# Two fused layers (attention, gated multi-scale EMA) on eight Trainium2 cores: a new order of the pieces on every engine, and a far sum that waits for both batches

## The chip, the cores and the metric

The kernel runs on the 8 cores of one Trainium2 chip. The 32 batches are split, 4 to a core; the cores do the same work on other data and don't exchange anything. The metric is the device time in microseconds of the slowest core.

## What is computed

x has the shape (32, 256, 256): batch, position, channel. Cut to what matters:

```python
# layer 1: attention of x (with a bias row by the batch's stage) on one side tensor
q = x + braak_embed[stage][..., None]
x = x + softmax(q @ side.T) @ side

# layer 2
ctx   = causal_ema(x, tau_ctx)
gated = x * sigmoid([x, ctx] @ Wg.T + bg)
h1    = gelu(x @ Wn1.T + bn1)
mod   = 0.5 + sigmoid(h1 @ Wn2.T + bn2)             # 32 modulators for each position
traces = [causal_ema(gated * mod[..., d], tau[d]) for d in range(32)]
temporal = sum_d traces[d] * softmax(blend, 0)[d]
gate = sigmoid(temporal @ Wtemp.T + btemp)
soma = gelu(x @ Wsoma.T + bsoma)
out  = (soma * gate) @ Wout.T
x = x + layernorm(out) * gamma + beta
```

causal_ema is the recurrence h = alpha*h + b along the 256 positions, with an alpha of its own for each of the 32 taus.

## The kernel before

A core takes its 4 batches as 2 pairs; N = 512 columns are the 2 x 256 positions of a pair. There are three stages, and the code names what belongs to them `first` (s = -1), `second` (s = 0), `last` (s = 1) and `final` (s = 2): `first` brings pair 0 through the attention, the context and the gates; `second` does the EMA products of pair 0 beside the attention of pair 1; `last` the EMA products of pair 1 beside the output of pair 0; `final` the output of pair 1.

The EMA is done without a recurrence, in chunks of CH = 16 positions. Inside a chunk, PE multiplies the modulators with a table of weighted powers for each distance j (`near_unit`, L928, and `near_rows`, L942), DVE multiplies this with the gated input (L1439, L1459), and POOL adds the product to `acc` (`add`, L450, `add_rows`, L460); DVE adds the first two distances itself (`add_own`, L1467 and L1476). PE has two banks for these products and so may be two ahead of DVE, and DVE may be RING = 5 products ahead of POOL. Across chunks, PE makes states (`states`, L1037), DVE weighs them (`weigh_states`, L1554), and PE spreads them over the positions (`far_rows`, L1077 to L1087, one call for each batch, into recP). `sum_far_rows(b)` on DVE (L1483) adds batch b of recP to `acc`. After it come `temporal_rows` (L1001), a tanh on ACT (L679), `gate_rows` (L1490), `output_rows` (L1011), squares (L687), the root on POOL (L499, L501), and `scale` and `finish` (L1497, L1507).

The attention: `first_bias` (L851) takes the bias row by a one-hot column, which DVE makes from the stages (`one_hot`, L1307 to L1309) once stages and embedding have landed; `first_queries` (L1322) forms the queries, `scores` (L960) the products, `least` (L1517), `exps` (L634), `turn_prob` (L900), `prob_high` (L655) and `prob_low` (L1528) lead to `attend` (L889 to L891). An fp32 value is split there into a high and a low half, and a product takes three matmuls. `residual` (L1543) forms x2. The second pair's bias goes through DRAM: DVE copies the rows (`keep_bias_rows`, L1328), SP stores them (L334) and loads them in every partition (L284), and POOL makes the queries (L427). `spin` (L862) is a matmul of zeros whose result nobody reads.

Setup work stands among this. The powers table for the near products is made in a high half on ACT (`near_high`, L603) and a low half on DVE (`near_low`, L1409, j < 8) or POOL (`near_powers`, L392, and `near_low`, L401, j >= 8). DVE copies powers in `far_rows` (L1389 to L1392), halves three bias columns in `halved_columns` (L1296) and splits the modulator weights in `mods_weights` (L1373 to L1377). POOL has `gate_weights` (L408), `keys_low` (L433) and `weights_low` (L417 to L421).

What sets the order: each of the five engines has one list of calls written out by hand at the end of its block, and an engine works through its list in order. Each call waits for semaphores (`wait_ge`, `need`). All loads and stores are issued by SP, in one queue.

```python
def sum_far_rows(b):
    need(dve, near_pool, NADD * (1 if s == PAIRS - 1 else b + 2))
    need(dve, far_ps, (s - 1) * 2 + b + 1)
    v = acc[:, pa, :, of(b)]
    dve.tensor_tensor(v, recP[:, :, of(b)], v, ALU.add).then_inc(sum_dv, 1)
```

## Time and profile before

| | |
|---|---|
| device time, median of 3 runs | 118.96 us |
| lowest and highest run | 118.16 and 119.47 us |
| profiled execution, span of its slowest core (core 1) | 121.3 us |
| spans of all cores in it | 111.9 to 121.3 us |
| profiled execution's own time beyond the span | not shown |
| PE busy on core 1 | 104.5 us (86%) |
| DVE | 89.7 us (74%) |
| POOL | 70.5 us (58%) |
| ACT | 51.4 us (42%) |
| bytes moved by DMA on core 1 | 7.42 MB |

The profile follows one execution. PE is the matmul engine, PEld its weight load, DVE the vector engine, ACT the scalar engine, POOL is GpSimd, and SPq is the queue that issues DMAs. A row of the timeline has the start and the duration in us, the engine, the line of the kernel, the operation with output and inputs, how many instructions are merged, and in brackets the idle time before with what ended it. The clock is the TensorE clock that was granted, as a share of the full 2.4 GHz.

### The profile page before, as it was taken

To read this page: it belongs to the slowest core of one execution; us is meant where nothing else is said; L and a number is where in the kernel's file an instruction comes from. 1 tells how busy PE (TensorE), PEld (TensorE's weight loads), DVE (VectorE), ACT (ScalarE), POOL (GpSimd) and SP (SyncE) were. 2 spreads that over 40 slices of the span, in tenths; PEclk is the share of its full clock that TensorE was granted. 3 is DMA by queue.
4 is the path that set the end of the run, shared out by engine and by line. 5 is a ranking of instruction groups with operands and counts; after the bars stand their busy time and mean duration, and the time that the engine had idled before them with its cause. 6 is when DMAs were issued, how large, how long until landed. Compare 5 with 4: busy or idle time off the path is not lost.

```text
span 121.3 us, 1740 instructions; the slowest of 8 cores (111.9 to 121.3 us)
## 1 busy us (share of the span) xinstructions
PE 104.5 (86%) x531; PEld 87.5 (72%) x531; DVE 89.7 (74%) x190; ACT 51.4 (42%) x125; POOL 70.5 (58%) x80
## 2 busy tenths in 40 slices
PE   6677970999369999999899999999999999999920
PEld 2316640998157999787579999988888999988800
DVE  1558699869998957999997985884668944535871
ACT  4009999306688846339176620002303320024420
POOL 4000391399999500298769875875881686349240
PEclk9999988578875888888888888888888888888887
DMA  0999696966400000000000000000000000002042
GB/s 3 204 279 285 192 182 93 260 229 189 165 0 0 0 0 0 0 0 5 0 0 0 0 3 5 0 0 0 3 0 0 0 5 0 0 0 86 0 169 91
DMA packets 3052, 7.42 MB, mean 61 GB/s; under 512 B 730, under 2 KB 868, under 8 KB 3044
## 3 DMA queue, kind: packets, MB, share of 16 engines
q1 hardware_dynamic: 3044, 7.33, 22.5%
q8 instruction: 4, 0.07, 0.2%
q14 instruction: 4, 0.03, 0.1%
HBM read 6.27 MB, written 1.05 MB: 60 GB/s over the span
## 4 chain that ended last, share of the span: by engine, by line
PE 67%; DVE 16%; DMA 6%; issue 3%; ACT 2%; SPq 1%; POOLq 1%; DVEq 0%; POOL 0%; ACTq 0%
PE nearP L942 7%; DMA kT<-in_f_chn 6%; PE tailP L1128 5%; PE recP L1037 4%; PE nearP L928 4%; PE attP L1011 4%; PE tailP L1001 4%; PE attP L1001 4%; PE tailP L1011 3%; PE attP L960 3%; PE recP L900 3%; PE recP L1082 3%; DVE early L1389 3%; DVE near L1409 3%; PE attP L889 2%
## 5 line engine op out<-in xcount | busy, mean ns | idle before, releaser
L460 POOL TENSOR_TENSOR acc<-acc,prod 128x416 f32<-128x416 f32 (+12 forms) x26 | 16.6, 638 | 11.3 <-DVE prod L1459 5.4
L1459 DVE TENSOR_TENSOR prod<-nearP,gT 128x480 f32<-128x480 f32 (+14 forms) x30 | 11.9, 421 | 10.9 <-PE nearP L942 10.8
L450 POOL TENSOR_TENSOR acc<-acc,prod 128x832 f32<-128x832 f32 (+12 forms) x13 | 14.7, 1132 | 3.6 <-DVE prod L1439 2.4
L942 PE MATMUL nearP<-ms,near 128*128 128x128 f32 (+4 forms) x64 | 13.2, 330 | 0.2 <-DVE prod L1459 0.2
L1439 DVE TENSOR_TENSOR prod<-nearP,gT 128x448 f32<-128x448 f32 (+11 forms) x22 | 10.6, 515 | 2.2 <-PE nearP L928 2.1
L942 PEld LDWEIGHTS nearP<-ms,near 128*128 128x128 f32 x64 | 10.9, 222 | 1.4 <-DVE prod L1459 0.5
L401 POOL TENSOR_TENSOR near<-Hw,near 128x512 fp32r<-128x512 f32 x4 | 5.1, 1288 | 10.2 <-ACT near L603 10.2
L1037 PE MATMUL recP<-gn,lv 128*128 128x256 f32 x32 | 9.9, 444 | 0.2 <-DVE Hw L1554 0.2
L928 PE MATMUL nearP<-ms,near 128*128 128x256 f32 (+4 forms) x32 | 9.5, 383 | 0.2 <-DVE prod L1439 0.2
L408 POOL TENSOR_TENSOR prod<-prod 128x512 f32<-128x512 f32 x1 | 1.3, 1264 | 12.2 <-DMA prod<-in_weights 12.2
L679 ACT ACTIVATE attP<-attP,cols 128x256 f32<-128x256 f32 x4 | 1.6, 446 | 15.9 <-PE attP L1001 15.9
L490 POOL TENSOR_TENSOR lv<-mN,leave 128x512 f32<-128x512 f32 x4 | 6.9, 1724 | 1.5 <-ACT mN L743 1.5
L1037 PEld LDWEIGHTS recP<-gn,lv 128*128 128x128 f32 x32 | 6.5, 222 | 1.3 <-issue 0.6
L603 ACT ACTIVATE near<-wrep,evenless 128x256 fp32r<-128x256 f32 x16 | 7.1, 503 | 0.0
L862 PE MATMUL tailP<-still 128*128 128x512 bf16 x17 | 6.3, 511 | 1.0 <-DVE still L1300 1.0
L928 PEld LDWEIGHTS nearP<-ms,near 128*128 128x128 f32 x32 | 6.0, 219 | 1.4 <-issue 1.1
L687 ACT ACTIVATE prob<-attP 128x256 f32<-128x256 f32 x4 | 1.5, 380 | 11.3 <-PE attP L1011 11.3
L889 PE MATMUL attP<-knh,probTh 128*128 128x256 f32 x8 | 3.1, 392 | 3.5 <-DVE probTl L1528 3.5
L1409 DVE SCALAR_TENSOR_TENSOR near<-wrep,y,near 128x256 fp32r<-128x256 f32 x8 | 5.6, 734 | 0.0
L889 PEld LDWEIGHTS attP<-knh,probTh 128*128 128x128 f32 x8 | 2.4, 298 | 4.1 <-DVE probTl L1528 4.1
L1554 DVE TENSOR_TENSOR Hw<-recP,wrep 128x512 f32<-128x512 f32 x8 | 5.4, 680 | 0.0
L1583 DVE TENSOR_TENSOR_SCAN attP<-alphaX,attP 128x256 f32<-128x256 f32 x8 | 5.1, 677 | 0.0
(186 smaller groups left out, 316.8 us busy)
## 6 DMA issues: line engine op xcount, KB each, us to landing
xT<-in_x_chn SPq DMA_DIRECT2D x2, 512.0 KB, 4.4
kT<-in_f_chn SPq DMA_DIRECT2D x2, 512.0 KB, 8.3
kn<-in_f_pos SPq DMA_DIRECT2D x2, 512.0 KB, 8.7
xn<-in_x_pos SPq DMA_DIRECT2D x2, 512.0 KB, 7.4
out<-y SPq DMA_DIRECT2D x4, 256.0 KB, 2.1
prod<-in_weights SPq DMA_DIRECT2D x1, 640.0 KB, 10.1
last_weights<-in_weights SPq DMA_DIRECT2D x1, 512.0 KB, 6.2
bias<-bias_rows SPq DMA_DIRECT2D x1, 256.0 KB, 8.5
```

Of the source, the lines that this page charges most:

```text
L450: pool.tensor_tensor(d, d, src, ALU.add).then_inc(near_pool, 1)
L460: pool.tensor_tensor(d, d, src, ALU.add).then_inc(near_pool, 1)
L603: act.activation(near[:, j, :], wrep[:, :], ACT.Copy, scale=evenless[:, j:j + 1]).then_inc(c_nearhi, 1)
L889: pe.matmul(dst, l[0], r[0], start=first, stop=False)
L928: ins = pe.matmul(p[:, at:at + CHN * k], near[:, j, t * P:(t + 1) * P], ms[:, pr, :].rearrange("p (c k) -> p c k", k=CH)[:, :, 0:k], start ...
L942: ins = pe.matmul(p[:, t * n:(t + 1) * n], near[:, j, t * P:(t + 1) * P], ms[:, pr, of(b)].rearrange("p (c k) -> p c k", k=CH)[:, :, 0:k], ...
L1001: ins = pe.matmul(tail[:, b, e * S:(e + 1) * S], WtF[:, k, e * P:(e + 1) * P], acc[:, pa, k, of(b)], start=(k == 0), stop=(k == CT - 1))
L1011: ins = pe.matmul(tail[:, b, t * D:(t + 1) * D], soma[:, pa, k, at], WoF[:, k, :], start=(k == 0), stop=(k == CT - 1))
L1037: ins = pe.matmul(recP[:, i % 2, (m % 2) * D:(m % 2 + 1) * D], lv[:, b * ST + m * REP // CS, at:at + REP, :].rearrange("p c n -> p (c n)") ...
L1409: dve.scalar_tensor_tensor(out=near[:, j, :], in0=wrep[:, :], scalar=powers[:, j:j + 1], in1=near[:, j, :].bitcast(F32), op0=ALU.mult, op1 ...
L1439: dve.tensor_tensor(dst, src, gv, ALU.mult).then_inc(near_dv, 1)
L1459: dve.tensor_tensor(dst, src, gv, ALU.mult).then_inc(near_dv, 1)
```

## The change

The lists of calls of all engines are put in another order. No call is added or taken away, and none is changed, but for one wait: the sum of batch b's far part waits until the far products of both batches of the stage are there.

```diff
@@ def sum_far_rows(b)
-                    need(dve, far_ps, (s - 1) * 2 + b + 1)
+                    need(dve, far_ps, s * 2)
@@ @block.sync
-            load_stages()
             load_columns()
             load_xT(0)
-            load_blend()
             load_kT(0)
             load_kn(0)
+            load_xn(0)
+            load_rows()
+            load_stages()
+            load_blend()
+            store_bias()
+            load_mods_weights()
             load_weights(0)
-            load_xn(0)
-            store_bias()
@@ @block.gpsimd
-            gate_weights()
             keys_low(0)
             near_powers(8)
+            near_powers(10)
+            gate_weights()
             first.next_queries()
...
@@ @block.gpsimd
-            second.leaving(0)
             second.add(12)
             second.add(13)
             second.add(14)
             second.add(15)
+            second.leaving(0)
...
@@ @block.tensor, end of the list
-            last.output_rows(0)
+            last.output_rows(1)
             last.near_rows(1, 8)
...
             last.near_rows(1, 13)
-            last.output_rows(1)
             last.near_rows(1, 14)
```

SP, from the start of the program, before. stI are the stages, gn holds the embedding at first, cols the columns, xT, kT, kn and xn the pair's inputs, prod the blend table (128x64) and the first weights.

```order
L306 DMA stI<-in_stage 128x4
L308 DMA gn<-in_embed 6x256
L312 DMA cols<-in_columns 128x10
L279 DMA xT<-in_x_chn 128x1024
L316 DMA prod<-in_blend 128x64
L290 DMA kT<-in_f_chn 128x1024
L296 DMA kn<-in_f_pos 128x1024
L320 DMA prod<-in_weights 128x1280
L302 DMA xn<-in_x_pos 128x1024
L334 DMA bias_rows<-gn 4x256
```

The same place in the changed kernel:

```order
L312 DMA cols<-in_columns 128x10
L279 DMA xT<-in_x_chn 128x1024
L290 DMA kT<-in_f_chn 128x1024
L296 DMA kn<-in_f_pos 128x1024
L302 DMA xn<-in_x_pos 128x1024
L328 DMA gamma_beta<-in_rows 128x512
L306 DMA stI<-in_stage 128x4
L308 DMA gn<-in_embed 6x256
L316 DMA prod<-in_blend 128x64
L334 DMA bias_rows<-gn 4x256
L324 DMA Wn<-in_wn 128x128
L320 DMA prod<-in_weights 128x1280
```

Stages, embedding and blend have moved behind the four input loads and the rows of gamma and beta; the first weights have moved behind the store of the bias rows.

DVE, from the last copy of far_rows to the first part of x2l, before. probTl is the low half of the turned probabilities, x2n the residual, Wn2h and Wn2l the modulator weights.

```order
L1392 COPY late<-y 32x128
L1409 SCALAR_TENSOR_TENSOR near<-wrep,y,near 128x256 x2
L1528 TENSOR_TENSOR probTl<-attP,probTh 128x512 x2
L1409 SCALAR_TENSOR_TENSOR near<-wrep,y,near 128x256 x2
L1523 RECIPROCAL rowinv<-rowsum 128x4
L1409 SCALAR_TENSOR_TENSOR near<-wrep,y,near 128x256 x3
L1345 COPY leave<-recP 128x256
L1543 SCALAR_TENSOR_TENSOR x2n<-attP,rowinv,xn 128x256 x4
L1409 SCALAR_TENSOR_TENSOR near<-wrep,y,near 128x256
L1517 TENSOR_REDUCE negmax<-recP 128x2
L1373 CAST Wn2h<-Wn 128x128
```

In the changed kernel, from the copy of leave to the same place:

```order
L1345 COPY leave<-recP 128x256
L1409 SCALAR_TENSOR_TENSOR near<-wrep,y,near 128x256
L1528 TENSOR_TENSOR probTl<-attP,probTh 128x512 x2
L1373 CAST Wn2h<-Wn 128x128
L1376 TENSOR_TENSOR Wn2l<-Wn,Wn2h 64x128
L1377 MEMSET Wn2l 64x128
L1409 SCALAR_TENSOR_TENSOR near<-wrep,y,near 128x256
L1543 SCALAR_TENSOR_TENSOR x2n<-attP,rowinv,xn 128x256 x2
L1296 TENSOR_SCALAR cols<-cols 128x2 x2
L1296 TENSOR_SCALAR cols<-cols 128x1
L1543 SCALAR_TENSOR_TENSOR x2n<-attP,rowinv,xn 128x256 x2
L1560 TENSOR_TENSOR x2l<-attP,x2h 128x512
```

Six of eight near rows have gone behind the residuals; the modulator weights have come ahead of them, and the three halved columns stand between the residuals of the two batches.

DVE, at the start of the last stage, before. acc is the running sum, L1459 the near products, L1476 the adds of DVE's own, L1483 the far sums.

```order
L1459 TENSOR_TENSOR acc<-nearP0,gT 128x2x256
L1459 TENSOR_TENSOR prod<-nearP1,gT 128x2x240
L1476 TENSOR_TENSOR acc<-acc,prod 128x2x16x15
L1459 TENSOR_TENSOR prod<-nearP0,gT 128x2x224
L1476 TENSOR_TENSOR acc<-acc,prod 128x2x16x14
L1459 TENSOR_TENSOR prod<-nearP1,gT 128x2x208
L1459 TENSOR_TENSOR prod<-nearP0,gT 128x2x192
L1483 TENSOR_TENSOR acc<-recP,acc 128x2x256 x2
```

In the changed kernel:

```order
L1459 TENSOR_TENSOR acc<-nearP0,gT 128x2x256
L1459 TENSOR_TENSOR prod<-nearP1,gT 128x2x240
L1476 TENSOR_TENSOR acc<-acc,prod 128x2x16x15
L1483 TENSOR_TENSOR acc<-recP,acc 128x2x256
L1459 TENSOR_TENSOR prod<-nearP0,gT 128x2x224
L1459 TENSOR_TENSOR prod<-nearP1,gT 128x2x208
L1476 TENSOR_TENSOR acc<-acc,prod 128x2x16x14
L1459 TENSOR_TENSOR prod<-nearP0,gT 128x2x192
L1483 TENSOR_TENSOR acc<-recP,acc 128x2x256
```

The far sum of batch 0 has moved ahead of three near products, and that of batch 1 stays behind them.

## Rows read from the trace of the kernel before

**Rows 1.** Spans and mean granted TensorE clock of cores 1 and 7

```profile
core 1: 121.3 us, clock 0.818
...
core 7: 117.6 us, clock 0.929
```

**Rows 2.** Windows, core 1: length; busy PE, PEld, DVE, ACT, POOL; clock, DMA, GB/s

```profile
60.00:75.00 15.00, 15.00 (x95) 13.63 (x95) 12.21 (x26) 7.01 (x14) 10.41 (x9) 0.81 0.00 1
```

**Rows 3.** Timeline, core 1, first 10 us: start, us, engine, line, operation

```profile
3.95 0.17 DVE L1307 CAST stF<-stI 128x4 f32<-128x4 int32 x1 [2.76 <-DMA gn<-in_embed]
...
4.63 2.08 PE L851 MATMUL attP<-gn,hot 128*128 128x256 f32 x4 [0.91 <-DVE hot L1309]
...
6.50 1.06 PE L862 MATMUL tailP<-still 128*128 128x512 bf16 x2
...
7.32 1.29 DVE L1322 TENSOR_TENSOR xT<-attP,xT 128x512 f32<-128x512 f32 x2 [1.37 <-DMA xT<-in_x_chn]
...
7.49 0.90 PE L857 MATMUL tailP<-gn,hot 128*4 128x256 f32 x2
...
9.91 3.69 PE L960 MATMUL attP<-kT,xT 128*128 128x256 f32 x16 [1.52 <-DMA kT<-in_f_chn]
```

**Rows 4.** Windows, core 1, while the first loads land

```profile
3.00:9.00 6.00, 4.48 (x10) 1.57 (x8) 3.43 (x16) 0.33 (x3) 0.00 (x0) 1.00 0.99 239
9.00:12.00 3.00, 2.09 (x10) 1.89 (x11) 2.46 (x19) 2.83 (x12) 0.00 (x0) 1.00 0.95 284
```

**Rows 5.** DMA issues, core 1: KB, us to landing

```profile
Wn<-in_wn SPq DMA_DIRECT2D x1, 64.0 KB, 8.4
```

**Rows 6.** Timeline, core 1, 14 to 29 us

```profile
14.58 3.17 DVE L1389 COPY early<-y 32x16 f32<-32x16 f32 x2
...
15.37 2.35 POOL L433 TENSOR_TENSOR knl<-kn,knh 128x1024 fp32r<-128x1024 f32 x1
...
21.37 0.42 PE L889 MATMUL attP<-knh,probTh 128*128 128x256 f32 x1 [3.54 <-DVE probTl L1528]
...
23.19 2.41 POOL L427 TENSOR_TENSOR xT<-bias,xT 128x1024 f32<-128x1024 f32 x1 [4.46 <-DMA bias<-bias_rows]
...
26.18 0.87 DVE L1543 SCALAR_TENSOR_TENSOR x2n<-attP,rowinv,xn 128x256 f32<-128x256 f32 x2 [1.11 <-PE attP L891]
...
26.97 2.36 POOL L419 TENSOR_TENSOR WL<-prod,WH 128x1024 fp32r<-128x1024 f32 x1
...
26.97 2.64 DVE L1409 SCALAR_TENSOR_TENSOR near<-wrep,y,near 128x256 fp32r<-128x256 f32 x1
```

**Rows 7.** Waits of PE, core 1: us in total, times, longest

```profile
PE recP L900 <- ACT prob L634: 3.2, 1, 3.2
```

**Rows 8.** Timeline, core 7, around 20 us

```profile
20.28 2.37 POOL L427 TENSOR_TENSOR xT<-bias,xT 128x1024 f32<-128x1024 f32 x1 [2.33 <-DMA bias<-bias_rows]
...
20.47 3.64 DVE L1409 SCALAR_TENSOR_TENSOR near<-wrep,y,near 128x256 fp32r<-128x256 f32 x2
```

**Rows 9.** Timeline, core 3: scores, first attend, residuals

```profile
9.14 5.71 PE L960 MATMUL attP<-kT,xT 128*128 128x256 f32 x16 [0.87 <-DMA kT<-in_f_chn]
...
20.98 0.39 PE L889 MATMUL attP<-knh,probTh 128*128 128x256 f32 x1 [2.26 <-DVE probTl L1528]
...
23.22 1.75 DVE L1543 SCALAR_TENSOR_TENSOR x2n<-attP,rowinv,xn 128x256 f32<-128x256 f32 x4
```

**Rows 10.** Timeline, first near product, core 1 and then core 7

```profile
47.08 0.70 PE L928 MATMUL nearP<-ms,near 128*128 128x512 f32 x2
...
50.91 0.67 PE L928 MATMUL nearP<-ms,near 128*128 128x512 f32 x2
```

**Rows 11.** Timeline, core 1: leaving, last far part, far sums

```profile
74.94 1.28 POOL L490 TENSOR_TENSOR lv<-mN,leave 128x512 f32<-128x512 f32 x1 [1.50 <-ACT mN L743]
...
76.91 0.42 PE L1087 MATMUL recP<-late,Hw 128*128 128x48 f32 x2
...
80.27 1.28 DVE L1483 TENSOR_TENSOR acc<-recP,acc 128x512 f32<-128x512 f32 x2
```

220 lines of the change are left out of this document (109 added, 111 removed).

## The prediction

> **What bounds the kernel now.** I read the spans of the cores first. The profiled execution's slowest core is core 1 with 121.3 us at a mean clock of 0.818, and core 7 has 117.6 us at 0.929 [rows 1]. The times of the runs have a median of 118.96 us, 2.3 us under that slowest span. Core 7 is the slowest core whose clock is 1.00 after its first 44 us, so I make the sum twice, on core 1 (the execution's own time) and on core 7, and take the second to the median: 118.96 - 117.6 = 1.36 us is what lies around core 7's span. The execution's own time beyond its span is not shown.
>
> Then the stretches: from 60 to 75 us PE is busy for 15.00 of 15.00 us [rows 2]. An order cannot shorten that part much. So the profile falls in two: a front that ends where PE starts the first near product of the second stage (47.08 us on core 1, 50.91 on core 7 [rows 10]) and a rest that PE fills. The rest is 121.3 - 47.1 = 74.2 us on core 1 and 117.6 - 50.9 = 66.7 on core 7.
>
> In the front the timeline shows a chain. The embedding lands at 3.95 us, PE makes the bias at 4.63, the scores start at 9.91 behind kT and take 3.69, and the first attend starts only at 21.37, after 3.54 us of idle PE; the last residual ends at 27.05 [rows 3, 6]. Later PE waits 3.2 us more for the softmax of the second pair [rows 7].
>
> **The change, part by part.** The instructions are the same ones; only orders differ and one wait is stricter. It has four parts that carry numbers.
>
> *SP's order.* Stages and embedding go behind four loads of 512 KB and one of 256 KB, 2.36 MB with the columns. What the trace shows of a queue with work in front: the 64 KB of Wn took 8.4 us from issue to landing [rows 5], with loads of the second pair ahead of it. Core 1 moves 239 GB/s from 3 to 9 us and 284 from 9 to 12 [rows 4], 1.43 + 0.85 = 2.28 MB by 12.0. The first big load is now issued second and not fourth, about one us earlier. So the embedding lands between 11.3 and 12.3 us; I take 12.0, against 3.95. The bounds of this wait: 1.5 us (if small loads do not queue, with five more issues of about 0.4 in front) and 9 us.
>
> The Trainium skill (DMA: Bandwidth & Descriptors, Queues, rings and completion order) says that each DMA engine consumes a queue's descriptors in ring order; by it the small load lands behind the 2.36 MB, and the Wn row agrees.
>
> *PE's and DVE's start.* From the embedding to the hot column was 0.6 us. PE then does the bias (4.63 to 6.71), the bias rows (0.90) and five spins (two took 1.06, start to start 0.43) before the scores: 12.6 + 2.1 + 0.9 + 5 x 0.43 = 17.8. DVE has hot, decays, powers and the blend's maximum before the queries (1.29 for two [rows 3]), and ends them at about 16.2, so PE is later. Scores start at 17.8 against 9.91: 7.9 us later; they end at 21.5 (core 3 took 5.71 for them [rows 9], that would be 23.5).
>
> *From the scores to the last residual.* Part of the delay is absorbed. On core 1 there were 7.8 us from the last score (13.6) to the attend; DVE stood in two copies for 3.17 us while POOL worked on knl [rows 6]. On core 3 it took 6.3 us (14.7 to 20.98 [rows 9]). The copies of far_rows are now done while the scores still run, so I take 6.3: the attend starts at 27.8, 6.4 late. It lasted 5.7 us with the residual on core 1, 4.0 on core 3 (20.98 to 24.97). What is new here is DVE's queue: Wn2h, Wn2l, one near row and the three halved columns stand ahead of or between the residuals. Before, halved_columns ran in the free time at 9 us. POOL is full at the same time (queries 2.41, the largest piece of weights_low 2.36 us [rows 6]). What such a meeting costs, the trace shows twice: one near row took 2.64 us where weights_low ran, though two residuals of the same size that read PSUM took 0.87 together [rows 6], and on core 7 two near rows took 3.64 us beside the 2.37 us of queries [rows 8]. Six such instructions stand there. The cost is 1.0 us if none meets POOL (their own durations) and about 8 if each waits out an operation of POOL. I take 3.5 us, nearer the core 1 row: one 2.2 us wait and one of 1.3. Sum: 27.8 + 4.0 + 3.5 = 35.3 for the last residual against 27.05: 8.2 us late on core 1.
>
> The Trainium skill (SBUF — State Buffer, Who interferes with whom) states the rule: copies, casts and tensor_scalar of SBUF data and instructions with two SBUF inputs exclude GpSimd for a whole instruction, those with one SBUF input do not. The trace agrees: the residuals, which read PSUM, took 0.44 each although POOL was working. By it all six of the moved instructions can be caught; that is the 8 us end.
>
> *From the last residual to the first near product.* It took 47.08 - 27.05 = 20.0 us on core 1 [rows 6, 10]. The idle 3.2 us [rows 7] have other work in them now, since hidden stands ahead of turn_prob; but the second pair's first scores (1.9 us), which used to run before the last residual, now follow turn_x2. 20.0 - 3.2 + 1.9 = 18.7, and 0.3 for the later context gives 19.0. First near product: 35.3 + 19.0 = 54.3; 7.2 us later than core 1 had it and 3.4 later than core 7.
>
> *The rest.* The far sum of batch 0 now waits for far_rows of both batches and stands two products earlier in DVE's queue. Behind it stand all the products, and PE may run two ahead. In the trace PE ends the second far part at 77.3, the two sums ran from 80.27 [rows 11]; its new place in the queue is reached at about 77.4. So this wait costs 0.1; if POOL's last adds of the stage are late, up to 1. They should be earlier, as leaving(0) is moved behind them (1.28 us and 1.50 of wait). Output_rows moves off the end; the last two products and the sums then have less cover: 0.3 to 0.5 us. On a core at full clock PE has about 2 us of idle between 44 and 90, the most that better orders can take. Net I take -0.8 +0.4 = -0.4, from -2 to +2.
>
> **Sum.** On core 7: 54.3 + 66.7 - 0.4 = 120.6, with 1.36 around it 121.96, so 121.9 us, 2.5% over the median. On core 1 the same gives 54.3 + 74.2 - 0.4 = 128.1 for its 121.3. All cores wait for the same volume of loads, so the differences between cores in the front should become small.
>
> **Rivals.**
> *Faster, by full cover.* The attend began at 21 us on cores whose scores ended at 13.6 and 14.7, so DVE and not the scores set it; with far_rows and near rows out of the way the way to the attend may shrink to 5.2 us, the six instructions may slip between POOL's, and the full-speed attend takes 3. Last residual 21.5 + 5.2 + 4.0 = 30.7, then 18.5 = 49.2, rest -1.5: 49.2 + 65.2 + 1.36 = 115.8 us. For it: 4 us of blocked copies are removed. Against it: POOL is as full as before. A variant is that small loads do not queue: then the start is 1.5 us late at most and the time 115 to 117. Against it: the Wn row. Together 0.22.
> *No change.* Core 7 sets the time now because the queries on POOL blocked its near rows (3.64 and more). If the moved work costs 1 us only, the last residual is at 32.8, near product at 51.5, rest -0.7: 118.9 us. 0.17.
> *Slower still.* Each of the three halved columns and of Wn2h, Wn2l waits out one operation of POOL: last residual at 39, near product 58, 125.7 us. 0.16, and it decides from the second blocked column on.
> *The stricter wait is what costs.* DVE stands in the far sum for the whole of far_rows (2.3 us), and PE stalls when two products are ahead. 1 to 2 us on top of the front. For it: all products stand behind. Against it: PE needs 2.3 us for that far part in any case. 0.05, inside the slower cases.
>
> **How the numbers follow.** The forecast has 0.40. The time is that of the forecast, 121.9. The range reaches from the full cover to each column blocked: 115.8 to 126. About 1% is what a measurement of this kernel can tell from no change. Slower by over 1% (above 120.15): the forecast, the two slow rivals: 0.61. Within 1%: 0.17. Faster: 0.22.
>
> **What would show it.** Right, if in the changed kernel's timeline the embedding lands at 11 to 12.5 us, the scores start near 17.8, the attend near 27.8, and halved_columns (L1296) take over 1 us between two residuals; and if the first near product is at 52 to 57 us. The steps are wrong if the embedding lands before 8 us (small loads do not queue), if the attend starts before 25, or if the rest is shorter than 65 us on a core at full clock. Most of the forecast hangs on the landing of the embedding.

## The result and the profile after

The changed kernel took 126.64 us (median of 5 runs, 126.43 to 127.38) and the kernel before, beside it, 118.74 us. The ratio is 1.072, with a 95% interval of 1.064 to 1.079. The forecast was slower by 2.5%, 121.9 us with a range up to 126.0. So the direction was right, and the size was outside the range.

In every execution a core's mean granted TensorE clock is either 0.91 to 0.99 or about 0.79 to 0.85 (0.89 in a few), nearly always the same on cores 0 and 1, 2 and 3, 4 and 5, 6 and 7, and a core at the lower clock needs 5 to 10 us more. I call a core full if its mean clock is above 0.9 and compare the spans of full cores beside the times. Around the slowest span lie 1.8 us (1.7 to 1.9) in all runs.

The spans of the changed kernel's profiled execution, with the mean clock, answer to [rows 1]:

```profile
core 0: 120.3 us, clock 0.991
core 1: 121.1 us, clock 0.992
...
core 7: 124.7 us, clock 0.965
```

No core was at the lower clock here. All 40 full cores of these five runs had a median span of 122.9 us; those of the kernel before, on the five chips of the experiments, had 112.9 to 113.2. So core for core the change costs nearly 10 us. Before, part of that was covered by cores 0 and 1 being at 0.81.

The front of the changed kernel on core 7, its slowest, in the timeline (start, duration, engine, line; in brackets the idle time and what ended it). It answers to [rows 3, 6, 8 to 10]:

```profile
12.54 0.17 DVE L1307 CAST stF<-stI 128x4 f32<-128x4 int32 x1 [11.34 <-DMA gn<-in_embed]
...
17.61 3.62 PE L960 MATMUL attP<-kT,xT 128*128 128x256 f32 x16
...
25.78 0.39 PE L889 MATMUL attP<-knh,probTh 128*128 128x256 f32 x1 [0.91 <-DVE probTl L1528]
...
27.09 0.48 DVE L1409 SCALAR_TENSOR_TENSOR near<-wrep,y,near 128x256 fp32r<-128x256 f32 x1
...
28.41 0.29 DVE L1296 TENSOR_SCALAR cols<-cols 128x2 f32<-128x2 f32 x3
28.94 0.88 DVE L1543 SCALAR_TENSOR_TENSOR x2n<-attP,rowinv,xn 128x256 f32<-128x256 f32 x2 [0.24 <-PE attP L891]
...
31.77 2.35 POOL L427 TENSOR_TENSOR xT<-bias,xT 128x1024 f32<-128x1024 f32 x1 [5.36 <-DMA bias<-bias_rows]
...
34.25 2.04 PE L960 MATMUL recP<-kT,xT 128*128 128x256 f32 x4 [3.29 <-POOL xT L427]
...
47.21 3.72 DVE L1409 SCALAR_TENSOR_TENSOR near<-wrep,y,near 128x256 fp32r<-128x256 f32 x4
...
47.82 1.40 POOL L419 TENSOR_TENSOR WL<-prod,WH 128x512 fp32r<-128x512 f32 x1 [5.11 <-ACT WH L611]
...
50.85 1.65 DVE L1543 SCALAR_TENSOR_TENSOR x2n<-recP,rowinv,xn 128x256 f32<-128x256 f32 x4
52.53 0.69 DVE L1567 SCALAR_TENSOR_TENSOR ms<-attP,ms 64x512 fp32r<-64x512 f32 x1
...
53.28 0.73 PE L928 MATMUL nearP<-ms,near 128*128 128x512 f32 x2 [1.62 <-DVE ms L1567]
```

The reader is to see a chain of late things: the embedding at 12.54 (3.95 on core 1 before [rows 3]), the bias of the second pair, which POOL waits 5.36 us for, PE waiting 3.29 for that, and at its end four near rows and four residuals on DVE ahead of the small ms that the first near product needs. The bias load is issued behind the first weights and the second pair's xT, and 10.0 us passed from its issue to its landing; its row among the DMA issues, with that of Wn, which now goes ahead of the weights [rows 5]:

```profile
bias<-bias_rows SPq DMA_DIRECT2D x1, 256.0 KB, 10.0
Wn<-in_wn SPq DMA_DIRECT2D x1, 64.0 KB, 1.9
```

The end of the changed kernel on the same core:

```profile
84.66 0.68 DVE L1483 TENSOR_TENSOR acc<-recP,acc 128x512 f32<-128x512 f32 x1
...
100.00 2.37 POOL L475 TENSOR_TENSOR x2b<-x2n,gamma_beta 128x1024 f32<-128x1024 f32 x1
102.33 1.01 POOL L460 TENSOR_TENSOR acc<-acc,prod 128x416 f32<-128x416 f32 x1
...
112.44 0.27 POOL L460 TENSOR_TENSOR acc<-acc,prod 128x32 f32<-128x32 f32 x1 [0.17 <-POOL acc L460]
...
112.74 0.69 DVE L1483 TENSOR_TENSOR acc<-recP,acc 128x512 f32<-128x512 f32 x1 [1.75 <-POOL acc L460]
...
113.49 1.99 PE L1001 MATMUL tailP<-acc,last_weights 128*128 128x256 f32 x8 [1.29 <-DVE acc L1483]
```

The sum at 84.66, which has the new wait, stands idle for nothing. The last sum waits 1.75 us for POOL's adds, and PE 1.29 us for the sum: the root and x2b, from 98.61 to 102.33 us, had been put ahead of these 13 adds.

### The profile page after: what moved, and what is told of

It reads as the page before. It is cut to its first block, busy times and chain, and to the rows that moved or that the text cites. A ratio compares the mean times of both kernels' runs of the same rounds, so it can differ in the third digit from the quotient of the medians.

```text
span 124.7 us, 1741 instructions; the slowest of 8 cores (120.3 to 124.7 us)
## 1 busy us (share of the span) xinstructions
PE 93.8 (75%) x531; PEld 76.6 (61%) x531; DVE 85.4 (68%) x190; ACT 50.9 (41%) x125; POOL 71.3 (57%) x80
## 4 chain that ended last, share of the span: by engine, by line
PE 39%; DVE 18%; DMA 14%; POOL 14%; issue 7%; SPq 3%; POOLq 1%; ACT 1%; DVEq 0%; ACTq 0%
POOL acc L460 9%; DMA bias<-bias_rows 8%; DMA gn<-in_embed 6%; PE nearP L928 5%; PE recP L960 4%; DVE near L1409 4%; PE tailP L1011 3%; PE attP L960 3%; PE tailP L1128 2%; PE nearP L942 2%; DVE attP L1583 2%; POOL xT L427 2%; POOL x2b L475 2%; PE attP L851 2%; PE tailP L1001 2%
## 5 line engine op out<-in xcount | busy, mean ns | idle before, releaser
L460 POOL TENSOR_TENSOR acc<-acc,prod 128x416 f32<-128x416 f32 (+12 forms) x26 | 16.9, 650 | 6.7 <-POOL acc L460 3.2
L1459 DVE TENSOR_TENSOR prod<-nearP,gT 128x480 f32<-128x480 f32 (+14 forms) x30 | 11.8, 419 | 7.0 <-PE nearP L942 6.5
L433 POOL TENSOR_TENSOR knl<-kn,knh 128x1024 fp32r<-128x1024 f32 x2 | 4.7, 2363 | 18.7 <-DVE evenless L1383 18.7
L942 PE MATMUL nearP<-ms,near 128*128 128x128 f32 (+4 forms) x64 | 11.9, 303 | 0.6 <-DVE prod L1459 0.5
L851 PE MATMUL attP<-gn,hot 128*128 128x256 f32 x4 | 2.1, 674 | 11.6 <-DVE hot L1309 11.6
L942 PEld LDWEIGHTS nearP<-ms,near 128*128 128x128 f32 x64 | 9.2, 190 | 2.2 <-DVE prod L1459 1.5
L928 PE MATMUL nearP<-ms,near 128*128 128x256 f32 (+4 forms) x32 | 9.2, 365 | 1.8 <-DVE ms L1567 1.6
L851 PEld LDWEIGHTS attP<-gn,hot 128*128 128x128 f32 x4 | 1.2, 325 | 12.3 <-DVE hot L1309 12.1
L1037 PE MATMUL recP<-gn,lv 128*128 128x256 f32 x32 | 8.1, 384 | 0.8 <-ACT gn L641 0.8
L1307 DVE CAST stF<-stI 128x4 f32<-128x4 int32 x1 | 0.2, 170 | 11.3 <-DMA gn<-in_embed 11.3
L960 PE MATMUL recP<-kT,xT 128*128 128x256 f32 x16 | 5.4, 498 | 3.3 <-POOL xT L427 3.3
L928 PEld LDWEIGHTS nearP<-ms,near 128*128 128x128 f32 x32 | 5.5, 198 | 3.6 <-DVE ms L1567 1.8
L1409 DVE SCALAR_TENSOR_TENSOR near<-wrep,y,near 128x256 fp32r<-128x256 f32 x8 | 6.8, 894 | 0.0
L960 PEld LDWEIGHTS recP<-kT,xT 128*128 128x128 f32 x16 | 4.0, 260 | 4.3 <-POOL xT L427 3.5
L419 POOL TENSOR_TENSOR WL<-prod,WH 128x1024 fp32r<-128x1024 f32 (+1 forms) x2 | 3.7, 1867 | 5.1 <-ACT WH L611 5.1
```

What stands on the lines that cost most here:

```text
L460: pool.tensor_tensor(d, d, src, ALU.add).then_inc(near_pool, 1)
L851: ins = pe.matmul(attP[:, 1, b * S:(b + 1) * S], hot[:, b:b + 1].to_broadcast([P, P]), emb, start=True, stop=True)
L928: ins = pe.matmul(p[:, at:at + CHN * k], near[:, j, t * P:(t + 1) * P], ms[:, pr, :].rearrange("p (c k) -> p c k", k=CH)[:, :, 0:k], start ...
L942: ins = pe.matmul(p[:, t * n:(t + 1) * n], near[:, j, t * P:(t + 1) * P], ms[:, pr, of(b)].rearrange("p (c k) -> p c k", k=CH)[:, :, 0:k], ...
L960: ins = pe.matmul(scoreP[:, b, t * S:(t + 1) * S], qT[:, k, b, t * P:(t + 1) * P], kT[:, k, b, :], start=(k == 0), stop=(k == CT - 1))
L1037: ins = pe.matmul(recP[:, i % 2, (m % 2) * D:(m % 2 + 1) * D], lv[:, b * ST + m * REP // CS, at:at + REP, :].rearrange("p c n -> p (c n)") ...
```

## The experiments

Eighteen kernels ran, two of them the changed kernel again, on five chips (a1 to a4 on one, b1 to b4 on the next and so on), each time with runs of the kernel before on the same chip. The table is made from the core spans of all their runs. "Full" is the median span of the full cores with their number, "low clock" how many cores were at the lower clock, "time" the median of the runs.

| kernel | full, us | low clock | time, us | before on the same chip, us |
|---|---|---|---|---|
| changed kernel, first measurement | 122.9 (40) | 0 of 40 | 126.64 | 118.74 |
| a1_old_loads | 120.4 (20) | 28 of 48 | 129.32 | 122.05; full 113.0 |
| a2_pool_end | none | 32 of 32 | 131.79 | the same |
| a3_new_front | none | 32 of 32 | 131.01 | the same |
| a4_new_rest | 115.5 (28) | 4 of 32 | 120.93 | the same |
| b1_after_again | none | 32 of 32 | 131.44 | 117.96; full 112.9 |
| b2_small_first | 114.6 (26) | 22 of 48 | 123.35 | the same |
| b3_old_loads_cast_later | 116.4 (28) | 20 of 48 | 125.17 | the same |
| b4_before_pool_tail | 122.1 (25) | 7 of 32 | 129.28 | the same |
| c1_front_new_rest_old | 112.5 (15) | 17 of 32 | 122.78 | 119.63; full 113.2 |
| c2_far_wait_alone | 113.6 (74) | 14 of 88 | 122.00 | the same |
| c3_new_rest_pool_back | 114.8 (30) | 2 of 32 | 120.75 | the same |
| c4_stages_first | 121.3 (30) | 2 of 32 | 125.44 | the same |
| d1_after_once_more | 121.4 (10) | 30 of 40 | 131.84 | 118.71; full 113.1 |
| d2_stages_first_blend_max_late | 117.0 (30) | 18 of 48 | 126.34 | the same |
| d3_front_new_pe_old | 114.6 (80) | 0 of 80 | 118.72 | the same |
| d4_c1_blend_max_late | 111.7 (20) | 28 of 48 | 122.18 | the same |
| f1_pe_old_to_attend | 111.5 (42) | 6 of 48 | 116.47 | 119.94; full 113.2 |
| f2_pe_old_blend_max_late | 113.6 (88) | 8 of 96 | 119.23 | the same |

A second measure is used below, since it hardly differs between full cores of a kernel: the rest, from the start of the first near product (L928) to the end of the last output product (L1011). It was 61.2 to 61.3 us on all six full cores of the kernel before, and 63.5 to 63.6 on six cores of the changed one (64.4 on core 2 and 65.8 on core 7, below).

### Front and rest apart

**a1_old_loads** gives SP's list back, all else changed.

```diff
 @block.sync
+            load_stages()
             load_columns()
             load_xT(0)
+            load_blend()
...
-            load_stages()
-            load_blend()
...
-            load_mods_weights()
```

> The changed kernel with SP's list of before; all else as changed. Theory 1 (the late embedding starts everything late, 12.5 against 4 us): embedding at about 4 us, scores at about 10, first near product 3 to 6 us earlier than in the changed kernel (53.3 on its core 7), time 121 to 123.5 us. Rival (the loads are not what costs, the orders of DVE and POOL are): the start is earlier but the first near product stays within 1 us of 53, time over 125.5.

The embedding landed at 3.3 to 4.3 us and the scores started at 9.2 to 11.4, but the full cores were only 2.5 us shorter (120.4). The first near product came at 47.4 to 48.7 us on three of the full cores, as the theory had it, and at 52.4 to 52.6 on the other three, as the rival had it. Part of the cause stands in DVE's timeline on core 5:

```profile
28.49 1.20 DVE L1373 CAST Wn2h<-Wn 128x128 fp32r<-128x128 f32 x1 [8.26 <-DMA Wn<-in_wn]
```

SP's old order brings Wn last, and the changed DVE list has its cast ahead of both residuals. The two lists fit each other only.

**a2_pool_end** puts two calls of POOL back in the changed kernel, **a3_new_front** has the front of the changed kernel and the rest of before, **a4_new_rest** the reverse, each with the far wait of its rest.

```diff
 @block.gpsimd, a2_pool_end
-            last.inverse_root(0)
-            second.residual_beta()
             last.add_rows(1, 3)
...
             last.add_rows(1, 15)
+            last.inverse_root(0)
             last.inverse_root(1)
+            second.residual_beta()
```

> The changed kernel with last.inverse_root(0) and second.residual_beta back behind the last add_rows on POOL. Theory (the 3.8 us of root and residual in front of batch 1's adds make POOL the last to finish, the second far sum late by 1.3 us and PE's near products by more): the PE wait before temporal_rows(1) goes, time 1.3 to 3.5 us less: 123.1 to 125.3. Rival (POOL's lateness at the end only mirrors PE's late arrival): within 0.6 us of 126.6.

```diff
 a3_new_front: SP as changed; PE, DVE, ACT and POOL as changed up to the start of the second stage's near products, from there as before
-                    need(dve, far_ps, s * 2)
+                    need(dve, far_ps, (s - 1) * 2 + b + 1)
 a4_new_rest: SP as before; the other engines as before up to that point, from there as changed, with the new wait
```

> The new order up to the first near product on every engine (and SP's whole new list), the old order behind it, with the old wait. The rest of before took 66.7 us on a core at full clock, the changed one's 71.4. If the rest's order alone makes that difference, the time is 4 to 5 us under the changed kernel: 121.5 to 123. Rival (the rest is long because of what the front leaves behind, cold PE and late POOL work): over 125.

> The old order up to the first near product on every engine (and SP's whole old list), the new order behind it, with the new wait. Theory (both halves cost, 3 to 4 us in front, 4 to 5 in the rest): 122.5 to 124 us against 118.7. Rival (all of it is the front's): within 1 us of 118.7.

All cores of the first two ran at the lower clock, so they decide nothing on full cores; among themselves and beside b1_after_again (127.3 us at the lower clock, on another chip) they are the same, with 127.8 and 127.5. The rest took 69.8 us on every core of a2_pool_end and 69.8 of b1_after_again, so at this clock POOL's two calls cost nothing. a4_new_rest is clear: 115.5 against 113.0, so the new rest costs about 2.5 us, less than the 4 to 5 that I expected, and about three quarters of what the change costs stands in the front.

**b1_after_again** and **d1_after_once_more** are the changed kernel itself on two other chips.

> The changed kernel itself, unedited, as the control for the other three of this call. 126 to 127 us where no core is throttled (first measurement 126.64); 1.5 us of span between the slowest full-clock core and the time. Where a die is at a granted clock of 0.81 to 0.84, 130 to 132.

> The changed kernel itself, unedited, as the control for d2. Full-clock cores' spans 120 to 125, median 122.9 as in the first measurement; 126 to 127 us in a run in which no die is throttled.

There it took 131.4 and 131.8 us, 1.130 times before (1.122 to 1.138) in the first case, with all or most cores at the lower clock. The ten full cores of d1 had a median of 121.4, near the 122.9 of the first measurement.

### Which load is late

**b2_small_first** moves two small loads in the changed kernel.

```diff
 @block.sync
+            load_stages()
             load_columns()
             load_xT(0)
+            load_blend()
...
             load_rows()
-            load_stages()
-            load_blend()
             store_bias()
```

> The changed kernel with two small loads moved back on SP: the stage weights with the embedding first of all, the blend weights behind the first load of xT. Nothing else is moved. Theory: most of what SP's new order costs is the late embedding behind 2.36 MB; with it first the embedding lands at 3.5 to 4.5 us, the scores start at 10 to 13, but the weights of the near blend (Wn) still land early (13 to 17), so that DVE's cast of them, which stands ahead of the last residual, doesn't wait as it did under the old loads (8.3 us on core 5). Last residual 25 to 29 (29.1 to 33.8 changed), first near product 47 to 50; time 122 to 124, 3 to 4 below the control. Rival (it is the bias load and POOL's chain behind it that set the pace, whatever the embedding does): last residual moves, but the first near product stays at 51 or later, time within 1 us of the control.

The full cores fell from 122.9 to 114.6. That is 8.3 us, twice what I expected. The first near product started at 40.8 to 46.1 us on the eight cores, against 51.2 to 54.6 in the changed kernel. The late small loads are thus the whole cost of the front, and the new front without them is shorter than the old (45.2 to 50.9).

**b3_old_loads_cast_later** is a1_old_loads with the cast of Wn behind the residuals.

```diff
 @block.vector
-            mods_weights()
             near_low(1)
             first.residual(0)
             halved_columns()
             first.residual(1)
+            mods_weights()
```

> The changed kernel with SP's whole order of before, as in a1_old_loads, and one move more: on DVE the cast of the near blend's weights (mods_weights) stands behind the second residual instead of ahead of the first. Theory: in a1_old_loads the front lost 4 to 5 us because DVE waited for Wn (8.3 us on core 5) with both residuals behind it. So here the last residual comes at 24 to 27, the first near product at 45 to 49, 2 to 4 earlier than in a1_old_loads (47.4, 48.7, 52.5), and the full-clock cores' span falls from 120.4 to about 117 in the middle. Rival (POOL's new order of the weights' low halves in front of the keys and the bias, or the near rows that DVE now takes ahead of the second unit's residual, set the first near product): it stays within 1 us of a1_old_loads.

116.4 against a1's 120.4, and the last residual ended at 21.4 to 24.4 us against 28.1 to 33.5. The wait for Wn was what a1 lost; the theory held.

**c4_stages_first** brings only stages and embedding forward.

```diff
 @block.sync
+            load_stages()
             load_columns()
...
             load_rows()
-            load_stages()
             load_blend()
```

> The changed kernel with one load alone moved: the stage weights (2 KB and the embedding behind it) go first on SP, as before; the blend weights stay behind the 2.6 MB. Theory: the embedding is what the first scores wait for; it lands at 3.3 to 4.5, the scores start at 10 to 11, and of the 8.3 us that b2_small_first gave back (full-clock cores 122.9 to 114.6) at least 6 are this load's. Rival (POOL's gate weights, and the recurrent weights' low halves behind them in POOL's order, wait for the blend weights): the keys stay late, the near product comes at 46 or later on most cores, and less than 4 us are given back.

Only 1.6 us came back (121.3), so the theory fell, though not to the rival as worded: it is DVE that waits for the blend weights with the queries behind it. DVE and PE on core 7:

```profile
3.31 0.17 DVE L1307 CAST stF<-stI 128x4 f32<-128x4 int32 x1 [2.12 <-DMA gn<-in_embed]
...
15.37 0.22 DVE L1351 TENSOR_REDUCE blM<-prod 128x2 f32<-128x64 f32 x1 [9.81 <-DMA prod<-in_blend]
...
15.71 1.29 DVE L1322 TENSOR_TENSOR xT<-attP,xT 128x512 f32<-128x512 f32 x2
...
17.05 5.15 PE L960 MATMUL attP<-kT,xT 128*128 128x256 f32 x12 [8.32 <-DVE xT L1322]
```

The changed list has blend_max() (L1351) ahead of the two queries (L1322). With the embedding in time, the blend weights, 32 KB behind the same 2.36 MB, hold the same queries.

**d2_stages_first_blend_max_late** moves that call.

```diff
 @block.vector, on top of c4_stages_first
-            blend_max()
             first_queries(0)
             first_queries(1)
+            blend_max()
```

> The changed kernel with the stage weights first on SP, as in c4_stages_first, and one move more: on DVE blend_max(), which waits for the blend weights, stands behind the two queries, as before, instead of ahead of them. The blend weights' load stays late. Theory: in c4_stages_first DVE waited 9.4 to 9.8 us for the blend weights with both queries behind the waiting instruction (they ran at 15.2 and 15.7); with blend_max behind them the queries are ready at 8 to 11, when xT(0) is there, and the scores start at 10 to 11 in place of 14.6 to 17.1; first near product 46 to 50 (50.2 to 55.2); full-clock cores' median 116 to 118 (121.3). Rival (what comes late is POOL's gate weights and the low halves behind them, which wait for the same load, and the scores don't matter): the scores start early, the first near product stays within 1 us of c4_stages_first.

117.0 us against 121.3, in the range expected. On core 7 the queries ran early and the wait for the blend came behind them:

```profile
7.36 1.29 DVE L1322 TENSOR_TENSOR xT<-attP,xT 128x512 f32<-128x512 f32 x2 [1.95 <-DMA xT<-in_x_chn]
...
13.35 0.22 DVE L1351 TENSOR_REDUCE blM<-prod 128x2 f32<-128x64 f32 x1 [4.70 <-DMA prod<-in_blend]
```

So with the blend weights alone late, most of the cost stays (121.3 us against the 114.6 of b2_small_first), and moving one of the two loads shows almost nothing. That the late embedding alone would cost as much is argued from its landing at 12.1 to 14.6 us; the blend weights first with the embedding late was not run. The other 2.4 us to b2 must go to something that the blend weights still hold (DVE's next calls, POOL's gate weights); this was not taken apart.

### The rest

**c2_far_wait_alone** is the kernel before with the one new wait.

```diff
-                    need(dve, far_ps, (s - 1) * 2 + b + 1)
+                    need(dve, far_ps, s * 2)
```

> The kernel before with only the one line of the wait changed: a batch's far sum waits for both batches' far products. All orders are before's. Theory: the wait costs nothing or nearly so, since PE makes both batches' far products one behind the other and DVE has its own rows to add meanwhile; full-clock spans within 0.5 us of before in this call, near product to last output 61.3 to 61.9. Rival (in before's DVE order the near rows that PE waits for stand behind the first sum, so that each later sum moves them): near product to last output 62.3 or more.

Nothing: ratio 0.997 (0.986 to 1.008), and the rest took 61.2 to 61.3 us on all eight cores. On core 2 PE ended the far part long before DVE came to the sum:

```profile
73.46 0.37 PE L1087 MATMUL recP<-late,Hw 128*128 128x48 f32 x2
...
76.48 1.28 DVE L1483 TENSOR_TENSOR acc<-recP,acc 128x512 f32<-128x512 f32 x2
```

The reverse, the changed orders without the new wait, was not tried.

**c3_new_rest_pool_back** is a4_new_rest with the edit of a2_pool_end.

```diff
 @block.gpsimd, on top of a4_new_rest
-            last.inverse_root(0)
-            second.residual_beta()
             last.add_rows(1, 3)
...
+            last.inverse_root(0)
             last.inverse_root(1)
+            second.residual_beta()
```

> The front of before and the rest of the changed kernel, as in a4_new_rest, with POOL's last part as before: inverse_root(0) and residual_beta() behind the 13 adds of batch 1's rows. Theory: of the 2.2 to 2.5 us that the new rest costs, the part behind the last temporal product's first half (8.9 in place of 7.5, 1.4 us) is the wait of the far sum of batch 1 for POOL's adds, which end 3.7 us later for these two calls. It goes: near product to last output 62.0 to 62.5 (a4 63.8), median span of full-clock cores 114 to 114.8. Rival (it is DVE's and PE's order that makes the sum late, POOL's adds are only the last to be seen, or the second half's inverse root is then the late one): still 63.5 or more.

The rest took 62.4 to 62.5 us on seven cores (63.3 on core 6) against 63.7 to 63.8 on all eight of a4, and the full cores 114.8 against 115.5. On core 3 of a4_new_rest:

```profile
102.61 0.69 DVE L1483 TENSOR_TENSOR acc<-recP,acc 128x512 f32<-128x512 f32 x1 [1.73 <-POOL acc L460]
...
103.36 1.99 PE L1001 MATMUL tailP<-acc,last_weights 128*128 128x256 f32 x8 [1.27 <-DVE acc L1483]
```

and on core 3 of c3_new_rest_pool_back, where PE's 16 products are one piece:

```profile
101.95 3.94 PE L1001 MATMUL tailP<-acc,last_weights 128*128 128x256 f32 x16
...
103.15 0.69 DVE L1483 TENSOR_TENSOR acc<-recP,acc 128x512 f32<-128x512 f32 x1 [0.41 <-POOL acc L460]
```

So 1.35 us are shown to be those two calls on POOL. For the 1.2 left (62.4 against the 61.2 of before), a wait of PE from 47 to 110 us on this core is a lead:

```profile
PE attP L1066 <- DVE ctxl L1589: 1.4, 1, 1.4
```

On core 3 of the kernel before the same row says 0.6, so 0.8 us may lie there. The second hidden product stands earlier in the new list than its context is ready. This was read, and not tried by itself.

One more cost of the new rest falls on some cores only. `second.leaving(0)` now starts on POOL within 0.1 us of DVE's first add of the last stage. On cores 3 and 7 of the changed kernel:

```profile
82.61 0.66 DVE L1476 TENSOR_TENSOR acc<-acc,prod 128x480 f32<-128x480 f32 x1
82.61 1.81 POOL L490 TENSOR_TENSOR lv<-mN,leave 128x512 f32<-128x512 f32 x1
...
82.94 1.28 POOL L490 TENSOR_TENSOR lv<-mN,leave 128x512 f32<-128x512 f32 x1
82.96 1.78 DVE L1476 TENSOR_TENSOR acc<-acc,prod 128x480 f32<-128x480 f32 x1
```

On six cores leaving took 1.75 to 1.81 us and the add 0.66; on cores 2 and 7 leaving took its usual 1.28 and the add 1.8, as long as if it had waited for POOL. These are the two cores with a longer rest: core 2 has 64.4 us where the others have 63.5. Core 6 of c3_new_rest_pool_back, which shows the same 1.78 us add, has 63.3 where the others have 62.4. So this meeting costs 0.9 us where it goes against DVE.

**b4_before_pool_tail** makes the same two POOL moves in the kernel before.

```diff
 @block.gpsimd
             last.add_rows(0, 15)
+            last.inverse_root(0)
+            second.residual_beta()
             last.add_rows(1, 3)
...
-            last.inverse_root(0)
             last.inverse_root(1)
-            second.residual_beta()
```

> The kernel before, with its old wait, and two moves on POOL alone: the last unit's inverse_root(0) and the second unit's residual_beta() stand ahead of the 13 adds of batch 1's rows, as in the changed kernel, instead of behind. Theory: the adds of batch 1 then end some 2 to 3 us later, and the sum of the far rows of batch 1, which waits for the last of them, holds the last temporal product: full-clock cores' spans 1.0 to 2.0 us above the kernel before in this call. Rival (before's tail has slack enough on POOL, and only the changed order of DVE and PE around it takes it away): within 0.5 us.

I expected 1 to 2 us, and it cost 9 (122.1 against 112.9). POOL on core 3, and a near product of PE behind it:

```profile
88.27 0.27 POOL L460 TENSOR_TENSOR acc<-acc,prod 128x32 f32<-128x32 f32 x1 [0.17 <-POOL acc L460]
93.62 0.22 POOL L499 TENSOR_SCALAR var<-var 128x2 f32<-128x2 f32 x1 [5.08 <-ACT prob L687]
...
94.61 2.34 POOL L475 TENSOR_TENSOR x2b<-x2n,gamma_beta 128x1024 f32<-128x1024 f32 x1
96.90 1.01 POOL L460 TENSOR_TENSOR acc<-acc,prod 128x416 f32<-128x416 f32 x1
...
98.50 0.69 PE L942 MATMUL nearP<-ms,near 128*128 128x128 f32 x2 [3.53 <-DVE prod L1459]
```

The root waits for ACT's squares, these for output_rows(0), and in before's PE list that comes after near_rows(1, 7). POOL stands still for 5.08 us with 13 adds behind it, of which DVE may be five ahead. Then DVE stops, and with it PE. The changed kernel moves output_rows(0) and the squares forward too, so there it is only the 3.7 us of the two calls. I had priced the calls and not the wait that comes with them.

The wait is only about half of the 9 us. The rest (in the sense above) took 69.5 us on this core against 61.2 on core 3 of the kernel before. PE stood 4.2 us for near products, against 0.3 before; while it stood, its granted clock fell to 0.50, the 1.2 GHz level, and the remaining 4.4 us go with that. Windows of core 3 of b4_before_pool_tail and of the kernel before (length; busy PE, PEld, DVE, ACT, POOL; clock, DMA share, GB/s):

```profile
97.00:107.00 10.00, 8.06 (x30) 7.43 (x31) 3.84 (x9) 0.00 (x0) 7.60 (x11) 0.50 0.00 0
...
90.00:100.00 10.00, 10.00 (x70) 9.48 (x70) 5.54 (x15) 1.68 (x8) 7.22 (x12) 1.00 0.01 2
```

All eight profiled cores of b4 had such a fall at 94 to 104 us. That is why their mean clocks are 0.906 to 0.931, and three of the seven cores that the table counts as low (0.888 to 0.900) may be of the same kind.

### The new front with the old rest

**c1_front_new_rest_old** takes b2's front and before's rest.

```diff
 @block.sync
+            load_stages()
             load_columns()
             load_xT(0)
+            load_blend()
...
 all other engines: the changed list to the second stage's first near product, then the list of before, with before's far wait
```

> The version that the runs so far point to: the changed kernel's order of the front on every engine (to the second unit's first near product) with the stage weights first of all and the blend weights behind the first load of xT on SP, as in b2_small_first, and the order of the rest, with its old far wait, as before. Theory: the front with the small loads first reaches the near product at 41 to 46 (b2_small_first: 40.8 and 46.1; before 45.2 to 50.9), the old rest takes 61.3 from there to the last output product (three cores of before) where the new takes 63.5 (eleven cores), so full-clock cores have spans of 107 to 115, 110 to 112 in the middle, and a run with no die throttled 115 to 116, 1 to 2 below before. Rival (the old rest is in step only with the old front: the near rows that the new front leaves to POOL and ACT come late for it): 63 or more from the near product to the last output, and no run under before's.

**d4_c1_blend_max_late** adds blend_max() behind the queries, as in d2.

```diff
 @block.vector, on top of c1_front_new_rest_old
-            blend_max()
             first_queries(0)
             first_queries(1)
+            blend_max()
```

> c1_front_new_rest_old with blend_max() behind the two queries on DVE, as before. Theory: in the new front with small loads first DVE still waits 1.5 to 2.0 us for the blend weights ahead of the queries; that goes, the scores start 1 to 2 earlier, and the full-clock cores' median falls from 112.5 to 111 to 112. Rival (the queries wait for xT(0) anyway, which lands at 8 to 9 us): no difference within 0.5 us.

Core for core both came out near what was expected, 112.5 us (110 to 112) and 111.7 (111 to 112). In time both lost, 122.8 and 122.2, where I had expected 115 to 116 of c1 in a run with no core at the lower clock: 17 of 32 and 28 of 48 cores were at it, some in every run.

**d3_front_new_pe_old** is c1 with PE's whole list as before.

```diff
 @block.tensor
             spin(tailP[:, 1])
-            first_bias()
-            bias_rows()
             spin(tailP[:, 1])
...
+            first_bias()
+            spin(tailP[:, 1])
+            spin(tailP[:, 1])
+            bias_rows()
             first.scores(0)
             first.scores(1)
+            turn_wrep()
+            turn_leave()
...
```

> c1_front_new_rest_old with PE's whole list as before (the other engines' fronts and SP's as in c1). Theory: PE's new front puts its two small bias products ahead of most of the spins and has another order of scores, turns and hidden; DVE's and ACT's order of the front are made for it, so the old PE order costs the front 1 to 3 us: full-clock median 113 to 115 (c1 112.5). Rival (PE's new front is what leaves the clock low so often in c1, 17 of 32 cores against 14 of 104 of before): fewer than a quarter of the cores are throttled, and the median run falls below before's.

The full cores lost 2 us to c1 (114.6), as the theory had it, and none of 80 was at the lower clock, as the rival had it. The two effects cancel: the time equals that of before and is not below it, 0.999 (0.993 to 1.004).

**f1_pe_old_to_attend** keeps d4 and takes PE's list of before only up to first.attend(1): six spins, first_bias(), two spins, bias_rows(), scores, then both turns of the weights. Behind it stands the new order, without the one spin between the second scores.

```diff
 @block.tensor, against d4_c1_blend_max_late
             spin(tailP[:, 1])
-            first_bias()
-            bias_rows()
...
+            first_bias()
+            spin(tailP[:, 1])
+            spin(tailP[:, 1])
+            bias_rows()
             first.scores(0)
             first.scores(1)
+            turn_wrep()
+            turn_leave()
...
+            open_gates()
             first.attend(0)
...
             second.scores(0)
-            spin(tailP[:, 1])
             second.scores(1)
-            open_gates()
```

> d4_c1_blend_max_late with PE's list of before up to first.attend(1) (spins ahead of and between the bias products, both turns of the weights right behind the scores, open_gates ahead of attend) and the new order from there to the first near product. Theory: it is the start of PE's new list, with the bias products ahead of nearly all spins, that goes with the lower clock; so under a quarter of the cores are throttled, while the second scores still stand behind the turns of x2: full-clock median 111.5 to 113, median time 116 to 118, below before's. Rival (the order behind attend goes with it: PE works there without a gap): again about half of the cores throttled, median time 121 to 123.

**f2_pe_old_blend_max_late** is d3 with the same move of blend_max().

```diff
 @block.vector, on top of d3_front_new_pe_old
-            blend_max()
             first_queries(0)
             first_queries(1)
+            blend_max()
```

> d3_front_new_pe_old with blend_max() behind the two queries on DVE. Theory: as c1 to d4 (112.5 to 111.7), 0.5 to 1 us: full-clock median 113.5 to 114, no core throttled, median time 117.5 to 118.5, within 1% of before. Rival (in d3 the second scores, in PE's old order, wait for the bias and DVE's start doesn't matter): 114.6 again.

f1 has the full cores of d4 (111.5) and 6 of 48 at the lower clock. It took 116.47 us against 119.94, a ratio of 0.978 with an interval of 0.968 to 0.987. So it is below the kernel before, but whether by 2% or more these runs leave unclear: six of it, from 114.1 to 121.7 us, on one chip. The four without a core at the lower clock took 114.1 to 116.7 us, nine such runs of the kernel before 115.7 to 119.9. It did not run beside the changed kernel; core for core it is 10 us under it. f2 gained 1 us on d3's cores, as expected, and in time is where before is; 8 of its cores were at the lower clock, at 121 to 126 us, where I had expected none. Three cores of f1's profiled execution:

```profile
core 0: 110.5 us, clock 0.958
...
core 2: 114.9 us, clock 0.928
...
core 6: 108.7 us, clock 0.980
```

## Why the prediction missed

**The embedding and the start were nearly right.** It landed at 12.54 us on core 7 and at 12.1 to 14.6 on the eight cores (12.0 forecast; all but one lie above its range of 11.3 to 12.3), and the scores started at 17.61 on core 7 and at 16.9 to 20.1 (17.8). That small loads stand behind 2.36 MB, as I took from [rows 5], held; b2_small_first shows that this costs 8.3 us. The 12.54 agrees with the ring order that the Trainium skill states (DMA: Bandwidth & Descriptors, Queues, rings and completion order). What I had not seen is that the blend weights hold the queries too, through DVE's new order; the forecast didn't depend on it because both loads stand together in the new list.

**From the scores to the last residual** I had the attend at 27.8 and the residual's end at 35.3; they came at 25.8 and 29.8. The 3.5 us for DVE standing behind POOL did not occur: the three halved columns took 0.29 us in all (over 1 us was my sign of being right), the part of Wn2l 0.28. POOL was idle there, from 26.4 us until the late bias load let it start at 31.77. I had noted POOL "as full as before" without asking what its own input was waiting for. Where POOL did work, as at 47.21, DVE was slower: four near rows took 3.72 us, 0.93 each against the 0.48 of the one at 27.09. By the Trainium skill (SBUF — State Buffer, Who interferes with whom) a DVE instruction with two SBUF inputs contends with a GpSimd instruction that reads SBUF. Both rows agree: POOL had nothing to do at 27.09, and worked from 47.82 on.

**From the last residual to the first near product** I took 19.0 us; it was 23.5 on core 7 and 20.9 to 22.4 on the others. The rows show the excess in the waits for the bias: 3.29 us of PE and then the four near rows and residuals ahead of ms. With the small loads first it was 17.3 and 18.6 us on cores 7 and 6 of b2_small_first, so the term fits a front whose loads are in time, and the late second pair is what it lacked. This miss and the one before nearly cancel, which was luck: 53.28 measured for the first near product, 54.3 forecast. On the eight cores it was 51.2 to 54.6.

**The rest is the step that failed.** The text was "Net I take -0.8 +0.4 = -0.4, from -2 to +2", so 66.3 us behind the first near product on core 7. It was 124.7 - 53.3 = 71.4, an error of 5.1 us against a total error of 4.7. Its parts, against the 66.7 of before:

- +2.2 to 2.5 us by the new order itself, on every core, as a4_new_rest and the rest measure show. Of it 1.35 us are the root and x2b ahead of POOL's 13 adds (c3), which the prediction did not mention at all. It counted the shorter cover for the end on PE at 0.3 to 0.5 and never went down POOL's list behind leaving(0). The other 0.9 to 1.2 us, whose cause is open but for the lead above, stand where I had a gain of 0.8.
- 0.9 us on core 7 and core 2, where leaving(0), whose move I had down as a gain, started just ahead of DVE's add.
- 1.4 us on core 7 alone, right behind the first near product, where that core's clock fell. Windows of core 7 (length; busy PE, PEld, DVE, ACT, POOL; clock, DMA share, GB/s), changed kernel:

```profile
53.30:57.00 3.70, 3.62 (x10) 2.50 (x11) 2.44 (x4) 0.00 (x0) 0.77 (x1) 0.66 0.00 0
57.00:61.00 4.00, 3.90 (x19) 2.97 (x17) 3.41 (x5) 1.70 (x4) 1.59 (x1) 0.89 0.00 0
```

and the kernel before:

```profile
50.90:54.60 3.70, 3.34 (x17) 2.30 (x16) 3.54 (x6) 1.70 (x5) 0.00 (x0) 1.00 0.00 0
```

  PE ran 10 matmuls in 3.7 us at a mean of 0.66 (part of the stretch at the 1.2 GHz level) where it had run 17 at the 2.4 GHz level. Ahead of the fall PE had waited 1.62 us for ms and before that 1.23 for the context. Why it fell here is open: on core 3 the same waits were 2.4 and 2.3 us, and the clock there stayed at 1.00 from 54 to 60 us. The stretch from the first near product to the second hidden product was 14.0 us on core 7, 12.6 on other cores.

The little left is around the span: 1.8 us where I took 1.36 from a difference of a median and another execution's core. The second sum, 128.1 us for core 1, has its front from the same steps and its rest from a core at a mean clock of 0.818; the measured core 1 was at 0.992 and took 121.1.

**The stricter wait** was rightly priced at nothing (0.1 forecast; c2 shows 0 on its own, and in the changed kernel the sum at 84.66 did not idle on core 7 and the one on core 3 idled 0.16 us), though the sum stands three products earlier and not two.

The bounds were wrong in kind. I gave the rest -2 to +2 from what PE has to gain: it is busy without a gap from 60 to 75 us [rows 2]. That says nothing about what another engine's list can lose by a call that waits, nor about the clock. b4_before_pool_tail shows how far that can go: 9 us by two calls, about half of them by the clock.

## What to carry to other kernels

When a list is reordered, write down for each call that moves forward what it waits for and how much stands behind it on its engine, on every engine to the end of the program; here two calls of 3.7 us ahead of 13 adds cost 1.35 us, and without the moves on ACT and PE that go with them 9, as PE stood and then ran at half clock. A late load may hide behind another one: bringing one of two loads forward gave 1.6 of 8.3 us, and looked like a proof that the load doesn't matter. Orders that are made together only work together; taking over one engine's list (a1, b4) tells of the seam as much as of the list, so compare halves cut at one point in time, as a4 and c1, and measure each half from a fixed event to another.

## What the runs showed of the hardware

The lower clock goes with PE's order at the start in most of the runs. Kernels whose PE list starts as before (a4, b4, c2, c3, d3, f1, f2) had 41 of 408 cores at the lower clock; those with the changed start (the changed kernel three times, a1 to a3, b2, b3, c1, c4, d2, d4) had 261 of 480. On one chip d4 had 28 of 48 and d3, with PE's list of before (and blend_max() ahead of the queries), 0 of 80. The pair alike in everything but PE's front is d4 and f1, 28 of 48 and 6 of 48, but on two chips. Windows of core 0 in the first measurement of the changed kernel:

```profile
20.00:24.00 4.00, 3.59 (x23) 2.21 (x21) 2.97 (x8) 3.42 (x12) 3.77 (x3) 1.00 0.94 253
24.00:40.00 16.00, 11.14 (x66) 8.66 (x65) 13.02 (x24) 13.82 (x32) 12.93 (x8) 1.00 0.59 157
```

and of the same core and kernel in d1_after_once_more:

```profile
20.00:24.00 4.00, 3.55 (x19) 2.45 (x17) 3.43 (x6) 1.55 (x7) 2.37 (x2) 0.97 0.36 111
24.00:40.00 16.00, 12.76 (x66) 10.07 (x67) 10.63 (x24) 12.56 (x31) 12.57 (x9) 0.81 0.81 196
```

PE had done nearly the same up to 24 us, busy for 11.4 us of it in both, and in one case the clock fell to 0.81 and stayed there. So it doesn't seem to be decided by this core's matmuls alone. The Trainium skill (TensorE: Matmul & The Clock Gate, Seeing it yourself) tells of a limiter that takes a whole die to 13/16 of the clock once three of its cores run dense matmuls. The 0.81 agrees; that two neighbouring cores go and the other two of the die stay at 0.94 or more (a1_old_loads: cores 2 and 3 at 0.80, cores 0 and 1 at 0.95 and 0.94) doesn't, and here the measurement decides. Whether PE's start brings it about, and by what, is open: the counts also differ from chip to chip (0 of 40, 32 of 32 and 30 of 40 for the same kernel), and c4, with the changed start, had 2 of 32.
